# Keys of the second attention stored in three row groups and read as 96 rows, constant query rows loaded in seven transfers

## What was changed

The high half of the keys (`kst[..., 1, :]`) is also stored to rows 0 to 31 of `kall_d`, so that high, low and high lie there as 96 consecutive rows and are read in one transfer; the seven remaining rows are read in a transfer of their own, issued before the wait for the stores. The waits on `k_stored` follow. The seven constant rows of `Q1` are loaded by seven transfers of one row. (Routed tiles of two widths, named in the change's short description, are in the kernel before and after alike.)

```diff
                 def keys1(b):
                     sp.wait_ge(k_low, b + 1)
                     sp.dma_start(kall_d[b, KLO:AT_MASK].rearrange("(x c) n -> x (c n)", x=2).rearrange("x (p s) -> p x s", s=SK), kst[b % 2]).then_inc(k_stored, 16)
+                    sp.dma_start(kall_d[b, KHI:KLO].rearrange("c (g s) -> (c g) s", g=NG), kst[b % 2][:, 1, :]).then_inc(k_stored, 16)
                     if b >= N_KEPT:
                         sp.wait_ge(s_full, (b - N_KEPT + 1) * NG)
-                    sp.wait_ge(k_stored, 16 * (b + 1))
-                    sp.dma_start(k1[b % N_KEPT][KLO:AUG, :, 0:SK], kall_d[b, KLO:AUG].rearrange("r (g s) -> r g s", g=NG)).then_inc(k_loaded[b % N_KEPT], 16)
-                    sp.dma_start(k1[b % N_KEPT][KHI:KHI + HD, :, 0:SK], kall_d[b, KHI2:AT_MASK].rearrange("r (g s) -> r g s", g=NG)).then_inc(k_loaded[b % N_KEPT], 16)
+                    sp.dma_start(k1[b % N_KEPT][AT_MASK:AUG, :, 0:SK], kall_d[b, AT_MASK:AUG].rearrange("r (g s) -> r g s", g=NG)).then_inc(k_loaded[b % N_KEPT], 16)
+                    sp.wait_ge(k_stored, 32 * (b + 1))
+                    sp.dma_start(k1[b % N_KEPT][KHI:AT_MASK, :, 0:SK], kall_d[b, KHI:AT_MASK].rearrange("r (g s) -> r g s", g=NG)).then_inc(k_loaded[b % N_KEPT], 16)
...
-                sp.dma_start(Q1[AT_MASK:AUG], qaug_d.rearrange("r (h t) -> r h t", h=NH)).then_inc(aug_loaded, 16)
+                for r in range(AUG - AT_MASK):
+                    sp.dma_start(Q1[AT_MASK + r:AT_MASK + r + 1], qaug_d[r:r + 1].rearrange("r (h t) -> r h t", h=NH)).then_inc(aug_loaded, 16)
...
-                        act.wait_ge(k_stored, 16 * (b - 1))
+                        act.wait_ge(k_stored, 32 * (b - 1))
...
-                        pe.wait_ge(aug_loaded, 16)
+                        pe.wait_ge(aug_loaded, 16 * (AUG - AT_MASK))
```

## The program it belongs to

```python
x = x + jnp.tanh(g_xattn[0]) * _L0_xattn_ref(_layernorm(x), ctx_2048, ctx_2048, ...)
x = x + jnp.tanh(g_ffn[0]) * _L0_ffn_ref(_layernorm(x), ...)
x = x + jnp.tanh(g_xattn[1]) * _L1_xattn_ref(_layernorm(x), ctx_2048, ctx_2048, mask_BxS2_bf1, ...)
x = x + jnp.tanh(g_ffn[1]) * _L1_ffn_ref(_layernorm(x), ...)

def _L1_xattn_ref(query, key, value, mask, Wq, Wk, Wv, Wo):
    ...
    Q = (query @ Wq).reshape(b, q_len, G, Hpg, dh)
    K = (key @ Wk).reshape(b, kv_len, G, dh)
    V = (value @ Wv).reshape(b, kv_len, G, dh)
    Q = Q / math.sqrt(dh)
    scores = jnp.einsum('bqghd,bkgd->bghqk', Q, K)
    rel = jnp.arange(kv_len)[None, :] - jnp.arange(q_len)[:, None]
    scores = scores + m * rel[None, None, None]
    scores = jnp.where(mask[:, None, None, None, :], scores, neg)
    w = jax.nn.softmax(scores, axis=-1)
    out = jnp.einsum('bghqk,bkgd->bqghd', w, V)
    return out.reshape(b, q_len, G * Hpg * dh) @ Wo
```

## The kernel as it stood

| | |
|---|---|
| median of 3 runs | 1884.06 us (1883.1 to 1885.45) |
| profiled execution | 1883.68 us, span 1881.8 us |
| busy share of the span: PE, DVE, ACT, POOL | 89%, 57%, 38%, 18% |
| chain that ended last: PE, DVE, ACT, issue, DMA | 68%, 9%, 8%, 8%, 4% |
| PE waits at L2326 put down to "issue", 990 to 1400 us | 42.7 us in 12 waits, longest 5.5 |
| PE wait before a matmul of L1954, at 1080.65 us | 8.10 us |
| `kall_d<-wproj` (store of keys) | x16, 180.5 KB, 2.5 us to landing |
| `work<-kall_d` (103-row read) | x16, 200.2 KB, no landing recorded |
| `work<-kall_d` (read of the high half again) | x16, 90.2 KB, no landing recorded |
| `work<-in_ctxT` | x32, 722.0 KB, median 4.1 us to landing |
| `big<-qaug_d` (seven query rows) | x1, 350.0 KB |

### Its profile

How to read it: one execution, slowest core, us unless ns; L and a number is a source line. 1 busy time by engine, 2 the same in 40 slices (tenths; PEclk the granted TensorE clock), 3 DMA queues, 4 the chain that set the end, 5 groups by cost and what they waited for, 6 DMA issues and landing times.

```text
span 1881.8 us, 34308 instructions
## 1 busy us (share of the span) xinstructions
PE 1676.1 (89%) x13867; PEld 1064.2 (57%) x13867; DVE 1074.5 (57%) x1902; ACT 715.3 (38%) x1126; POOL 335.4 (18%) x330
## 2 busy tenths in 40 slices
PE   1989999999899999999999758787878899999999
PEld 1446666666564777764555434444443565777764
DVE  4645555555556777744646325444443667777755
ACT  2432111221242667652213314444432422666631
POOL 0011111110231222210401101111100502222244
PEclk9989999999899999999999988999899999999999
DMA  5010111110212777751320242221101122777734
GB/s 199 1 48 17 48 33 33 33 47 2 90 39 108 274 297 279 277 188 60 101 66 23 65 104 72 63 67 55 57 23 48 74 96 85 293 292 277 273 115 141
DMA packets 72731, 209.99 MB, mean 112 GB/s; under 512 B 16281, under 2 KB 38361, under 8 KB 66457
## 3 DMA queue, kind: packets, MB, share of 16 engines
q1 hardware_dynamic: 48880, 158.25, 24.0%
q0 software_dynamic: 9280, 30.42, 5.2%
q10 hardware_dynamic: 14448, 19.55, 3.2%
HBM read 173.05 MB, written 30.51 MB: 108 GB/s over the span
## 4 chain that ended last, share of the span: by engine, by line
PE 68%; DVE 9%; ACT 8%; issue 8%; DMA 4%; ACTq 2%; SPq 1%; POOL 0%; DVEq 0%
PE psum L1954 42%; PE psum L2191 6%; PE psum L2381 4%; ACT work L1060 3%; PE psum L2326 3%; PE psum L2077 3%; DMA work<-in_w_expert 3%; PE psum L2062 2%; PE psum L2365 2%; PE psum L2236 2%; DVE big L1791 1%; DVE work L1862 1%; DVE work L1769 1%; DMA work<-in_ctxT 1%; PE psum L2088 1%
## 5 line engine op out<-in xcount | busy, mean ns | idle before, releaser
L1954 PE MATMUL psum<-big,work 128*128 128x256 f16 (+3 forms) x2880 | 261.3, 252 | 9.2 <-DVE big L1775 8.8
L1954 PEld LDWEIGHTS psum<-big,work 128*128 128x128 f16 (+1 forms) x2880 | 241.0, 106 | 37.1 <-issue 13.7
L1954 PE MATMUL psum<-nT_hi,work 128*128 128x400 f16 (+1 forms) x1088 | 209.9, 335 | 0.4 <-issue 0.4
L1954 PE MATMUL psum<-work,wproj 128*128 128x361 f16 x960 | 172.9, 340 | 6.5 <-issue 5.3
L1954 PE MATMUL psum<-wproj,work 128*128 128x512 f16 (+3 forms) x1152 | 163.2, 301 | 16.2 <-DVE wproj L1849 16.2
L1862 DVE TENSOR_REDUCE work<-psum 100x2 f32<-100x722 f32 x128 | 113.0, 904 | 100.7 <-PE psum L2326 99.4
L2191 PE MATMUL psum<-work,big 128*128 128x512 f16 (+3 forms) x663 | 149.4, 384 | 5.2 <-DVE x L1742 4.5
L1954 PEld LDWEIGHTS psum<-nT_hi,work 128*128 128x128 f16 (+1 forms) x1088 | 109.6, 101 | 76.2 <-issue 3.4
L2236 PE MATMUL psum<-work,big 128*128 128x512 f16 (+1 forms) x576 | 134.4, 379 | 19.9 <-DVE big L1784 19.8
L1954 PEld LDWEIGHTS psum<-work,wproj 128*128 128x128 f16 x960 | 98.4, 104 | 74.8 <-issue 14.5
L1954 PEld LDWEIGHTS psum<-wproj,work 128*128 128x128 f16 (+1 forms) x1152 | 96.1, 109 | 77.7 <-DVE wproj L1849 16.9
(11 more groups left out here) (222 smaller groups left out, 2599.9 us busy)
## 6 DMA issues: line engine op xcount, KB each, us to landing
wproj<-in_w_expert SPq DMA_DIRECT2D x20, 2176.0 KB, 8.3
work<-in_w_expert SPq DMA_DIRECT2D x20, 2176.0 KB, 9.0
work<-in_ctxT SPq DMA_DIRECT2D x32, 722.0 KB, 4.1
ys_d<-big ACTq DMA_DIRECT2D x24, 512.0 KB, 3.2
xn_d<-norm SPq DMA_DIRECT2D x26, 256.0 KB, 2.0
big<-in_w_attn SPq DMA_DIRECT2D x6, 1024.0 KB, 12.7
ys_d<-big ACTq DMA_DIRECT2D x16, 256.0 KB, 4.1
work<-kall_d SPq DMA_DIRECT2D x16, 200.2 KB
```

Source lines behind the costliest of these rows:

```text
L1954: ins = nc.tensor.matmul(dst, stationary(sh, k), moving(mh, k), start=n == 0, stop=n == total - 1)
```

## Expected

TensorE was taken to set the pace of the second attention, standing still once a batch for the keys. From 1884 us, 50 for the loop and 24 for the entrance came off: 1810 us, range 1794 to 1836.

## Timing with the edit

Change in run time: -4.4%.

| | before | after |
|---|---|---|
| median | 1883.58 us (1882.02 to 1885.45, 4 runs) | 1798.97 us (1798.63 to 1807.16, 4 runs) |
| span of the profiled execution | 1881.8 us | 1796.8 us |
| mean granted TensorE clock | 0.962 | 0.979 |
| one batch of the loop | 20.7 us | 15.6 us |

The ratio is 0.9561, 95% interval 0.9532 to 0.9589: 84.6 us faster. Ratios here are formed from the single runs, so they differ a little from the quotient of the two medians (0.9551).

The account below looks back on a forecast made before the run.

Parts of the forecast that it names:

- the loop: Second attention's batches: 42.7 us of waits and 11 of clock, less 4 for new small waits, give 50 us.
- the entrance: Before the loop: TensorE and ScalarE wait for a late context load; of 24 us, 20 back, plus 4 of clock.
- The read of the keys: Second attention, each batch: TensorE idles 3.50 us before the first `largest`; keys come about 9 us earlier, so the wait vanishes.
- The slow read: Key read in each batch: seems to run on one engine, 13.2 us; a 96-row read should land in 3 to 4.
- the 103-row read: The prediction's name for the slow key read in each batch, said to run on about 1.3 of 16 engines.
- the term for the clock: At the entrance: 4 us expected back from a higher TensorE clock, besides 20 us of waiting.
- new waits on the maxima: In the loop: small waits on the maxima that then show, taking 4 us off the gain.
- The second store: Storing keys in each batch: the extra store costs perhaps 0.5 us.
- The seven query transfers: Loading the query's constant rows in seven transfers: not waited for, no gain or cost counted.
- Slower, the other side: Key read stays at 13 us, bound by 722-byte pieces; extra store adds 0.5 us in sixteen batches: 1892 us; slower 0.03.

## Looking back

### Why the prediction was right

The kernel went from 1883.6 to 1799.0 us, 84.6 us less; the forecast was 1810 us, from 1884, in a range of 1794 to 1836. **Main cause:** a DMA of 71 rows went over a single DMA engine at about 20 GB/s, and TensorE waited for it in 13 of the 16 batches, and at the entrance for a context load held up behind it. With nothing but that transfer cut into 64 and 7 rows the kernel before takes 1799.6 us. With all the rest of the change it takes 1799.0, so the rest is worth nothing that could be measured here.

The total came nearer than its terms: the loop was forecast 17 us too small and the entrance 4 us too large, and the two errors partly cancelled.

- *"The read of the keys is what TensorE waits for."* Right. Before, the waits put down to "issue" (no releaser in the profile) ahead of a batch's first score matmul came to 45.5 us in 13 batches; after, they are gone.
- *"The slow read seems to run on one engine, and 96 rows will be spread."* Right in mechanism, wrong in its description: the slow transfer, called the 103-row read, has 71 rows (`KLO` = 32 to `AUG` = 103) and 200 KB. The 290 KB are the sum of it and of the 32-row read behind it, which was spread (99 GB/s in the microsecond in which most of it moved). 205,000 bytes at 20 GB/s are 10.3 us of the 13.2 us that passed from issue to use. With the late read enlarged from 96 to 97 rows the kernel took 1957.6 us, with a DMA share of 0.07 at 20 GB/s while it ran. With 95 rows it took 1803.3 us and the share was 0.27 to 0.41, with 94 rows 1837.8 us and 0.16, at 43 GB/s. These fit one, five and two engines of sixteen, each the largest number up to 16 that divides the rows. The 96-row read is over 3.2 us after its issue, as forecast (3 to 4). The Trainium skill states this rule in "DMA: Bandwidth & Descriptors", section "Why a DMA increments its semaphore by 16 and not by 1": a transfer takes the largest k up to 16 that divides the slowest dimension of both access patterns. By that rule the read of before had k = 1, as 71 is prime, and the traces with 71, 97, 95 and 94 rows agree.
- *"The slow issue ahead of the context load delays the entrance; 20 us of waiting and 4 of clock come back."* Measured 19.8 us in all, by the first score matmul in the two traces. The kernel in which only the first three batches kept the old reads took 1818.8 us, which is 19.8 more as well, though its own trace has the entrance 23.1 us later. The path was right, and so nearly was the waiting: 24.3 us in two waits became 5.4 in one, 18.9 back for 20. What failed is the term for the clock. From 1040 us to the first score matmul TensorE's busy time fell from 39.5 to 38.6 us, so 0.9 us came back and not 4; behind the wait of 5.4 us that is left, the 36 matmuls take 3.91 us where they took 3.46 before. Of the context's delay, 7.8 us were the held issue (8.38 to 0.60) and 3.9 the load itself (9.39 to 5.47). In the chain of waits the eight query transfers of about 0.65 us each now stand ahead of the store of the second batch's keys, and so of that context's load.
- *"The loop gives 50 us: 42.7 of waits and 11 of clock, less 4 for new waits on the maxima."* This is the term that was most off: the stretch from first to last score matmul shrank by 67 us. The waits were 45.5 us, as the window of the forecast ended at 1400 us and left out the thirteenth (2.8 us at 1408). The clock gave back 23.9 us and not 11: TensorE's busy time in the stretch fell from 250.8 to 227.0 us with the same 1634 matmuls recorded, while the mean granted clock rose from 0.89 to 0.97. In five batches of the middle it fell by 10%, 1.63 us a batch where the forecast had 0.9, a figure for which it gives no working. The missing 8% of clock, taken on the whole batch of 20.7 us and not less, would have been 1.7 us. Of the 4 us of new waits 2.5 came, as TensorE's idle time in the stretch fell by 43.0 and not by 45.5 us; its waits on VectorE's maxima are 11.8 us in 28 places after and 10.0 in 21 before.
- *"The second store costs perhaps 0.5 us."* It costs nothing that could be measured: the kernel with the single store and the read cut into 64 and 7 rows is as fast (1799.6 and 1799.0 us). Both stores land 2 us later than the one before, but so does the single store of that kernel (4.2 us). The keys are ready 3.8 us early, where the forecast left about 5.5.
- *"The seven query transfers are not waited for."* Right: with them alone the time was 1880.9 beside 1883.2 us, ratio 0.9993 (0.9983 to 1.0003).

Why the clock counts for so much shows in one stretch of the kernel before, just behind a wait of 3.5 us. The two lines under it are from another batch of the same kernel, behind a wait of 2.62 us:

```profile
1243.19:1248.50 5.31, 5.31 (x18) 2.75 (x19) 1.25 (x2) 0.47 (x1) 0.00 (x0) 0.50 0.36 132
```

```profile
1203.04 0.48 PE L2326 MATMUL psum<-work,big 103*100 103x361 f16 x2 [2.62 <-issue]
1203.36 2.03 PE L1954 MATMUL psum<-work,wproj 128*128 128x361 f16 x12
```

In the first stretch TensorE is busy throughout, at 0.50 of full speed, which is the 1.2 GHz level; twelve matmuls of the key projection took 3.82 us here and 2.03 us at full clock. The clock fell within the wait of 3.5 us (0.77 in the microsecond from 1242, 0.50 in the next). The Trainium skill, "TensorE: Matmul & The Clock Gate", Part 1, has it that throttled is the default and that activity releases it; the trace agrees. But the clock did not fall behind every wait: behind those of 2.62 and 2.85 us the same twelve matmuls took 2.03 us, full clock. With the read slowed to 94 rows the four batches with waits of 1.0 to 1.5 us kept a clock of 1.00 and a busy time of 14.8 us each; behind three longer waits of that kernel (2.06 to 2.65 us) the twelve matmuls took 3.18 to 3.59 us. So the length of a wait alone does not decide, and what does is left open here. On average the price is not proportional to the length: 3.5 us of waiting a batch cost 5.2, and in those four batches 1.2 us of waiting cost 1.4 (a batch of 16.9 us beside 15.6).

Slower, the other side, was argued with pieces of 722 bytes that are slow wherever they lie. They are not slow wherever they lie: every kernel here moves the same pieces, and their rate went from 20 GB/s on one engine to 154 GB/s in the microsecond in which the 96-row read ran fastest.

One thing stays open. The stretch behind the last score matmul is 1.7 us longer in the trace after (462.1 beside 460.4). With the read cut into 64 and 7 rows it is 461.0, with the query transfers alone 460.6, so this may be no more than the spread between executions.

### What to carry to other kernels

Look at the number of rows of each transfer that something waits for, and cut it so that the large part divides by 16: 71 rows into 64 and 7 was worth 84 us of 1884, and one row too many (97 for 96) cost 159 us. The sign in a profile is a low DMA share, near 1/16, during a transfer that is waited for, and the next issue on the same queue standing for microseconds. Price a wait of TensorE with the matmuls that run at half clock behind it, read from their own durations and in several batches, as they differ from batch to batch.

### What the runs showed that I had not expected

A transfer on one engine also holds the queue that issued it. The next issue on SyncE's queue took 7.38 us in a batch of the kernel before, behind 71 rows, and 0.61 us behind 96 rows in the kernel after (the context load at 1075.18). In the kernel with 97 rows it was the context load, an innocent transfer, that was held:

```profile
1059.53 0.71 SPq L716 DMA_DIRECT2D work<-kall_d  x1
1060.28 13.07 SPq L699 DMA_DIRECT2D work<-in_ctxT  x1
1073.40 5.54 SPq L705 DMA_DIRECT2D big<-work  x8
```

With 94 rows, at the rate of two engines, the issue that follows took 3.7 to 5.1 us. So a badly divided transfer delays also what stands behind it and needs none of its data; that is how a slow read of keys came to cost 20 us at the entrance, where TensorE waited for the context. The context load behind such a read also lands late by itself: two loads at the entrance took 9.5 us behind 71 rows and 10.3 behind 94, and three took 5.5 behind 96 (medians, from the load's issue). Why the load itself is slower is not shown.
